# First loads, statistics and transposes of five phases moved into the phase ahead; rows kept in SBUF from the second feed-forward on

## The diff under test

A class for each kind of phase (`LocalStart`, `FfnStart`, `MixerStart`, `IntStart`) holds the phase's first tiles and the semaphores that they use; the phase ahead is handed this object as `following` and calls it in its own queues. Waiting for landed stores moves from a phase's end into the next phase's sync queue (`arrived.all`). The second feed-forward writes its rows to `kept.token_rows` instead of DRAM; the mixer and the integer feed-forward read and write them there. The feed-forwards are unrolled, and in the second one the output scaling moves from VectorE to ScalarE (`by_act`).

```diff
+class LocalStart:                      # tiles Hs, HT, Y lie in kept.rows
+    def load(self, sp):
+        for k in range(4):
+            for half in range(2):
+                sp.dma_start(self.Hs[:, k, cols], self.x_pad[0, ...]).then_inc(self.h_in[k], 16)
+    def turn(self, pe, bank):
+        pe.wait_ge(self.h_in[0], 32)
+        self.nc.tensor.transpose(bank[:, 0:P], self.Hs[:, 0, :], self.kept.ident[:, :]).then_inc(self.turned, 1)
+    def take(self, act, bank):
+        act.wait_ge(self.turned, 1)
+        self.nc.scalar.copy(self.HT[:, 0, :], bank[:, 0:P]).then_inc(self.ht_ready, 1)
...
 phase_project_norm, sync (phase_ffn does the same if its rows go to DRAM):
+                sp.wait_ge(stored[0], 16)
+                following.load(sp)
                 for j in range(2):
                     store(TURNS - 1, j)
-                for j in range(2):
-                    sp.wait_ge(stored[j], 16 * TURNS)
 ... tensor, scalar, last:
+                following.turn(pe, pH)
+                following.take(act, pH)
...
 phase_window_attention, sync:
-                for k in range(RING):
-                    load_h(Tile(None, k))
+                arrived.all(sp)
...
+                    if n == TILES - 4:
+                        for u in range(2):
+                            sp.wait_ge(stored[u], 16 * 4)
+                        following.load(sp)
-                for u in range(2):
-                    sp.wait_ge(stored[u], 16 * (TILES // 2))
 ... tensor, after the step of tile n:
+                    if n == TILES - 1:
+                        pe.wait_ge(spun, 2 * TILES)
+                        following.turn(pe, pQK[:, 0, :], ident)
 ... gpsimd:
+                    if n < TILES - 2:
+                        following.power(pool, n - (TILES - 4))
 ... vector, from tile TILES - 4 on:
+                    if TILES - 4 < n < TILES - 1:
+                        following.normalise(dve, n - (TILES - 3))
+                    if n < TILES - 2:
+                        following.take_stats(dve, n - (TILES - 4))
+                    if n == TILES - 1:
+                        following.take(dve, pQK[:, 0, :])
...
+class FfnStart:                        # load: chunks 0 and 1 of h and of the residuals
+    def take_stats(self, dve, n):
+        dve.wait_ge(self.h_in[n % 2], 32 * (n // 2 + 1))
...
+        norm_stats(...).then_inc(self.var_in, 1)
...
 phase_ffn, sync:
+                if ln:
+                    arrived.all(sp)
+                    for n in range(2, 4):
+                        start.load_h(sp, n)
 ... vector, step n:
+                        start.take(dve, pT[:, :], n + 1)
                     if ln and live(n + 2):
+                        start.take_stats(dve, n + 2)
                     if live(n):
                         for k in range(KT - 1):
                             hidden_features(k)
                     if ln and live(n + 2):
+                        start.normalise(dve, n + 2)
 ...
+                        if by_act:
+                            nc.vector.scalar_tensor_tensor(shift[:, v], mv[:, v, :, 0], -1.0, rstd[:, v], ...).then_inc(shift_out, 1)
 ... scalar, between the first and the second gate of step n + 2:
+                def norm(n):
+                    act.wait_ge(shift_out, n + 1)
+                    for t in range(CT):
+                        last = nc.scalar.activation(token_rows[:, n, t, :], Y[:, n % 2, t, :], ACT.Identity, ...)
+                    last.then_inc(done, 1)
...
+class MixerStart:                      # in the second feed-forward: chunks 0 and 1
+    def gpsimd(self, pool, n):
+        if n in (5, 6):
+            self.power(pool, n - 5)
+    def vector(self, dve, n, rows_ready):
+        if n in (6, 7):
+            self.shift_by(dve, n - 6)
+        if n in (5, 6):
+            dve.wait_ge(rows_ready, n - 4)
+            self.take_stats(dve, n - 5)
+    def scalar(self, act, n):
+        if n in (7, 8):
+            self.norm(act, n - 7)
...
 phase_l1_attention: no sync block; rows in and out are kept.token_rows; the engines no longer all
 wait for set_up at the start, only take_v, gather and take_mixed do; at the end:
+                following.turn_weights(pe, (pF[0], pF[1], pK))
+                following.turn(pe, pV, ident)
+                following.take_weights(dve, (pF[0], pF[1], pK))
+                following.take(dve, pV[:, :])
```

More of the change, by code:

```diff
@@ L98, in sems, with __init__, all @@
         return [self.sem(f"{name}{k}") for k in range(n)]
+class Landing:
+    def __init__(self, s, name, per):
+        self.sems, self.count = s.sems(name), 16 * per
+    def all(self, eng):
+        for sem in self.sems:
+            eng.wait_ge(sem, self.count)
 class Kept:
@@ L1184, in steps @@
                 step(Tile(None, n))
+                if lead:
+                    lead(n)
         def run(t, *ops):
@@ L1310, in take_h @@
                 def take_h(t):
+                    if t.turn is None and t.k == 0:
+                        return
                     act.wait_ge(turned, t.k + 1)
@@ new lines, in _, with __init__, rows, load_h @@
+                steps(dve, step, 3, 1, lead)
+class FfnStart:
+    def __init__(self, nc, s, room, h_pad, residuals, own, b2r):
+        self.nc, self.h_pad, self.residuals, self.own, self.b2r = nc, h_pad, residuals, own, b2r
+        self.room = room
+        self.h_in, self.x_in = s.sems("h_in"), s.sems("x_in")
+        self.mhalf_set, self.in_step, self.stats_passed = s.sem("mhalf_set"), s.sem("in_step"), s.sem("stats_passed")
+        self.var_in, self.rstd_in, self.h_normed, self.turned, self.ht_ready = (
+            s.sem(n) for n in ("var_in", "rstd_in", "h_normed", "turned", "ht_ready"))
+    @staticmethod
+    def rows(x, n):
+        return x.rearrange("b (c t p) d -> b c p t d", t=CT, p=P)[n // (S // CH), n % (S // CH)]
+    def load_h(self, sp, n):
+        if n >= 2:
+            sp.wait_ge(self.turned, n - 1)
+        for half in range(2):
+            cols = slice(half * D // 2, (half + 1) * D // 2)
+            sp.dma_start(self.room["H"][:, n % 2, :, cols], self.rows(self.h_pad[:, 1 - half:1 - half + S, cols], n))\
+                .then_inc(self.h_in[n % 2], 16)
+    def load_x(self, sp, n):
+        for r, x in enumerate(self.residuals):
+            sp.dma_start(self.room[f"X{r}"][:, n % 2], self.rows(x, n)).then_inc(self.x_in[n % 2], 16)
+    def load(self, sp):
+        for n in range(2):
+            self.load_h(sp, n)
+        for n in range(2):
+            self.load_x(sp, n)
+    def halves(self, pool):
+        self.nc.gpsimd.memset(self.room["mhalf"][:, :], -0.5).then_inc(self.mhalf_set, 1)
+        pool.wait_ge(self.mhalf_set, 1)
+    def power(self, pool, n):
+        r = self.room
+        pool.wait_ge(self.var_in, n + 1)
+        self.nc.gpsimd.tensor_tensor(r["rstd"][:, 0, n % 2], r["veps"][:, 0, n % 2], r["mhalf"][:, :], ALU.pow).then_inc(self.rstd_in, 1)
+    def take_stats(self, dve, n):
+        r = self.room
+        dve.wait_ge(self.h_in[n % 2], 32 * (n // 2 + 1))
+        if n > 0:
+            dve.wait_ge(self.h_normed, n)
+        st = Step(dve, self.in_step, 2, n, self.stats_passed)
+        norm_stats(self.nc, dve, st, r["stats"], r["mv"][:, 0, n % 2], r["veps"][:, 0, n % 2], r["H"][:, n % 2]).then_inc(self.var_in, 1)
+        st.end()
+    def normalise(self, dve, n):
+        r, u = self.room, n % 2
+        dve.wait_ge(self.rstd_in, n + 1)
+        for t in range(CT):
+            last = self.nc.vector.tensor_scalar(r["H"][:, u, t, :], r["H"][:, u, t, :], r["mv"][:, 0, u, t, 0:1], r["rstd"][:, 0, u, t:t + 1],
+                                                ALU.subtract, ALU.mult)
+        last.then_inc(self.h_normed, 1)
+    def turn(self, pe, bank, ident, n=0):
+        pe.wait_ge(self.h_normed, n + 1)
+        if n > 0:
+            pe.wait_ge(self.ht_ready, n)
+        for t in range(CT):
+            last = self.nc.tensor.transpose(bank[:, t * P:(t + 1) * P], self.room["H"][:, n % 2, t, :], ident[:, :])
+        last.then_inc(self.turned, 1)
+    def take(self, dve, bank, n=0):
+        dve.wait_ge(self.turned, n + 1)
+        k = 2 * (-(-HIDDEN // P))
+        self.nc.vector.tensor_scalar(self.room["HT"][:, n % 2, :], bank, self.own[:, k:k + 1], self.own[:, k + 1:k + 2], ALU.mult, ALU.add)\
+            .then_inc(self.ht_ready, 1)
@@ new lines, with __init__, turn_weights, take_weights @@
+class IntStart:
+    def __init__(self, nc, s, sems, kept, hidden):
+        self.nc, self.kept, self.hidden, self.KT = nc, kept, hidden, hidden // P
+        self.weights = {"wg": s.sb("wg", [P, hidden]), "wu": s.sb("wu", [P, hidden]), "wd": s.sb("wd", [P, self.KT, D])}
+        self.room = {"HT": s.sb("HT", [P, 2, CH])}
+        self.rows = kept.token_rows[:, :, :].rearrange("p (c t) d -> p c t d", t=CT)
+        self.weights_turned, self.weights_ready, self.turned, self.ht_ready = (
+            sems.sem(n) for n in ("weights_turned", "weights_ready", "turned", "ht_ready"))
```

(166 more changed lines are left out.)

353 lines of the change are left out of this document (186 added, 167 removed).

## What the kernel has to compute

```python
x = layernorm(x + attention16(x))                    # 16 heads of 8: projections, heads, output projection
for l in range(2):                                   # inside one block, x0 is its input
    h = shift_token(x)                               # half of the features from the row above
    q, k, v = heads(h @ wqkv[l])                     # 8 heads of 64; l2norm, scales, rotary
    x = x + local_attention(q, k, v) @ wo[l]         # window of 64
    h = norm(shift_token(x)) * lg[l] + lb[l]
    a, g = split(h @ w1[l] + b1[l])                  # 2 x 341
    x = x + (a * gelu(g)) @ w2[l] + b2[l]
x = layernorm(x0 + x)
x = layernorm(x + taylor_attention(norm(x) * ln_w + ln_b))   # 16 heads of 8, 1 + s + s*s/2
x = layernorm(x + (silu(x @ wg) * (x @ wu)) @ wd)            # integer weights / 127, hidden 384
```

## The kernel as it stood

| what | before |
|---|---|
| time, median of 3 runs | 1877.52 us (1877.05 to 1878.03) |
| profiled execution, its own time | 1877.34 us |
| its span | 1875.6 us |
| busy: PE / DVE / ACT / POOL | 1640.5 / 1455.1 / 1245.7 / 793.5 us |
| mean granted TensorE clock | 0.93 |

### Profiler output for the unedited kernel

The page is one execution under the profiler, slowest core; times in us unless marked ns, Lnnn a source line. Parts: engine busy times, 40 slices in busy tenths (PEclk is TensorE's granted clock), DMA queues, the critical chain, the costliest instruction groups (busy, mean ns, idle before and its releaser), DMA issues. The chain is left out here.

```text
span 1875.6 us, 42842 instructions
## 1 busy us (share of the span) xinstructions
PE 1640.5 (87%) x14858; PEld 823.0 (44%) x14858; DVE 1455.1 (78%) x2995; ACT 1245.7 (66%) x2532; POOL 793.5 (42%) x605
## 2 busy tenths in 40 slices
PE   6599999999999999389999959699999778599877
PEld 4123323222322322346666636366666545244445
DVE  6799999999999993679999946499989578333346
ACT  5188888888888888159888932288888711364421
POOL 4202211211211241468888812388888434544301
PEclk9589999999999999679999989899999989698889
DMA  5113110100000100301000012100000132100022
GB/s 170 53 35 121 31 39 23 29 19 19 19 19 24 29 4 2 92 14 27 21 21 25 19 46 76 34 19 26 21 21 25 27 80 80 54 12 13 12 84 62
DMA packets 136519, 72.49 MB, mean 39 GB/s; under 512 B 50690, under 2 KB 131260, under 8 KB 136124
## 3 DMA queue, kind: packets, MB, share of 16 engines
q1 hardware_dynamic: 134988, 69.54, 13.3%
q10 hardware_dynamic: 1392, 1.12, 0.2%
HBM read 49.37 MB, written 20.98 MB: 38 GB/s over the span
## 5 line engine op out<-in xcount | busy, mean ns | idle before, releaser
L928 DVE TENSOR_REDUCE hd_top<-hd_pX 128x1 f32<-128x512 f32 x1024 | 624.0, 683 | 31.7 <-PE hd_pX L772 31.7
L898 ACT ACTIVATE hd_E<-hd_pS 128x1024 f32<-128x1024 f32 x512 | 524.8, 1025 | 81.2 <-PE hd_pS L788 59.2
L772 PE MATMUL hd_pX<-l_K,l_Q 48*128 48x512 bf16 x1024 | 342.9, 396 | 26.0 <-DMA l_Q<-q_parts 21.4
L805 PE MATMUL hd_pO<-hd_E,l_V 128*32 128x256 f32 x4096 | 328.1, 392 | 18.0 <-ACT hd_O L873 17.8
L788 PE MATMUL hd_pS<-l_Q,l_K 50*128 50x512 bf16 x1024 | 310.7, 384 | 1.2 <-ACT hd_E L898 0.9
L720 POOL TENSOR_TENSOR hd_inv<-hd_OS,hd_minus 128x16 f32<-128x16 f32 x32 | 92.7, 2898 | 452.2 <-ACT hd_OS L886 440.0
L1341 ACT ACTIVATE w_pS<-w_pS,w_nb 128x128 f32<-128x128 f32 x512 | 178.4, 361 | 29.7 <-DVE w_nb L1428 29.6
L1375 POOL TENSOR_TENSOR w_C<-w_C,w_N 128x1024 f32<-128x1024 f32 x64 | 151.1, 2361 | 104.7 <-DVE w_N L1404 104.7
L1386 POOL TENSOR_TENSOR w_inv<-w_ss,w_mhalf 128x16 f32<-128x16 f32 x64 | 186.2, 2910 | 7.1
L805 PEld LDWEIGHTS hd_pO<-hd_E,l_V 128*32 128x32 f32 x4096 | 81.9, 108 | 171.6 <-issue 125.1
L1401 DVE TENSOR_TENSOR w_C<-w_pQK,early_tab 128x512 f32<-128x512 f32 x128 | 87.8, 686 | 75.2 <-ACT w_SQ L1319 75.2
(11 more groups left out here) (250 smaller groups left out, 2963.3 us busy)
## 6 DMA issues: line engine op xcount, KB each, us to landing
l_Q<-q_parts SPq DMA_DIRECT2D x192, 32.0 KB
l_K<-k_parts SPq DMA_DIRECT2D x168, 32.0 KB
m<-w_Y SPq DMA_DIRECT2D x64, 64.0 KB, 1.6
f_H<-m SPq DMA_DIRECT2D x32, 128.0 KB
f_X<-m SPq DMA_DIRECT2D x16, 256.0 KB, 3.1
q_parts<-pj_ptq SPq DMA_DIRECT2D x8, 384.0 KB, 2.5
k_parts<-pj_ptk SPq DMA_DIRECT2D x8, 384.0 KB
pj_X<-in_L_attn_embedding_dram SPq DMA_DIRECT2D x8, 256.0 KB, 3.2
```

What stands on the lines that cost most here:

```text
L772: nc.tensor.matmul(px[:, :], Q[m.j][rows, m.z, b, t * P:(t + 1) * P], K[m.j][rows, b, k * 512:(k + 1) * 512], start=True, stop=True).then_ ...
L805: last = nc.tensor.matmul(pO[VW * b:VW * b + VW, cols], V[n.j][:, b * NT + g, :], E[g % SLOTS][:, b, cols], start=(g == 0 and half == 0), ...
L898: nc.scalar.activation(E[g % SLOTS][:, 2 * k:2 * k + 2, :], pS[k][:, :, :], ACT.Exp).then_inc(exped[k], 1)
L928: nc.vector.tensor_reduce(top2[m.z][:, ROW_ORDER[q], k:k + 1], pX[slot][:, :], AX.X, ALU.max).then_inc(topped, 1)
```

## Expected

The prediction took the seams between phases, where nothing is saturated, as the place of gain, and VectorE to bound the second feed-forward. Savings 5.5 + 5 + 7 + 12.5 + 20 + 4 = 54 us, less 5, gave 1828.5 us, range 1812 to 1845.

## Timing with the edit

The kernel now needs 2.7% less time.

The kernel with the change takes 1827.95 us (median of 4 runs, 1825.60 to 1828.19) against 1877.53 us before: ratio 0.9729, 95% interval 0.9716 to 0.9742, which is 49.6 us less. The profiled execution took 1825.60 us itself, the fastest of the four, with a span of 1823.8 us.

A forecast was written before the change was run, and what follows sets the result against it.

The forecast's parts named there:

- The main mechanism: At the seams between phases nothing is saturated; store, wait, barriers and load leave gaps that starting the next phase early shortens.
- The four seams without a feed-forward's normalisation behind them: Ahead of second and first local attention, integer feed-forward and mixer: 5.5, 5, 7 and 12.5 us saved.
- The two seams from attention to feed-forward: Some 16 us lie open; VectorE must fit moved work into the attention's tail, loads still wait: 10 us saved each.
- The second feed-forward: Bound by VectorE; output scaling moves to ScalarE, about 1 us per chunk, mixer's first statistics come in: 4 us saved.
- The 4 us that the forecast leaves for the mixer's statistics: In the second feed-forward, the mixer's first statistics offset part of the scaling's gain of about 1 us per chunk.
- The 5 us taken off for new waits: Across the kernel, new waits in the in-order queues take 5 us off the summed saving of 54 us.
- The forecast's way to end slower: VectorE stalls in attention tails, table swaps cost each of 24 chunks 0.5 us, seams gain nothing: about 1890 us; slower 0.02.

## Looking back

### Why the prediction was right

Main cause: each phase used to begin with a chain of store, wait, barriers, load, statistics and transposes in which TensorE stood still, and the change lets the first part of the next phase run under the phase ahead. The six seams, from a phase's last projection to the next phase's first, fell from 95.7 to 37.7 us. With only these early starts undone, and the rows still in SBUF, the kernel took 1860.44 us instead of 1827.95, 32.5 us more, and the seams were 86.2 us again. The main mechanism was forecast as it came. That the sum, 1828.5 us, came within 0.6 us of the measurement is luck: two of its terms were off by about 4 us each in opposite directions, and by the spans of the profiled executions the kernel got 51.8 us shorter, where 49 were forecast.

- The four seams without a feed-forward's normalisation behind them (5.5, 5, 7 and 12.5 us forecast, 30 in all) lost 5.1, 5.0, 6.8 and 13.3 us, 30.2 in all. The method, to read the gap between the last useful operation and the first projection and to leave room for a barrier, held. The barrier was given 1.5 us; from the last operation to the first projection behind it, it left 1.95 us ahead of the second attention and 1.5 us ahead of the mixer.
- The two seams from attention to feed-forward were put at 10 us each, with the cost in VectorE's tail counted in. They lost 13.9 us each, and the tails ahead of them, from the last query and key projection to the last output projection, grew from 27.3 and 27.4 us to 33.1 and 33.0: 16.4 us saved instead of 20. This is the first mis-sized term. The moved work is 5.8 us of VectorE a tail (1.4 us of statistics twice, 1.1 us of normalising twice, 0.8 us of scaling). In the first tail 5.0 us of it stand ahead of the last tiles' reductions, which start up to 6.0 us later; so the tail seems to be a chain through VectorE there, though VectorE is busy for only 22.0 of its 33.1 us. That is read from the timelines and not tried by itself. With the early starts undone the tails were 27.3 and 27.4 us as before. That GpSimd computes the norm factor of the second prepared chunk ahead of its scaling of the last tile is not the cause: with this one step later the tails were 32.1 and 35.0 us.
- The second feed-forward was put at 4 us, by a scaling of about 1 us per chunk on VectorE less the mixer's statistics. It lost 8.0 us: the second mis-sized term. The scaling was priced as it runs undisturbed. The row of 1.11 us for four operations, from which the prediction worked, is the last chunk's, beside which GpSimd does nothing; over all chunks the 32 operations took 772 ns each before, because GpSimd's two additions to the rows start at the same moment. With the scaling back on VectorE the phase took 87.2 us instead of 75.7, and with the additions left out too the operations fell from 780 to 344 ns and the phase to 72.8 us. For the other chunks ScalarE's scaling frees VectorE of 3.14 - 1.22 = 1.9 us each. The 4 us that the forecast leaves for the mixer's statistics were too much as well: the early starts cost the phase 2.4 us (75.7 against 73.3 us without them).
- The 5 us taken off for new waits: outside seams, tails and the second feed-forward the kernel grew by 2.8 us. Whether new waits are what it is made of is not shown.
- The forecast's way to end slower, stalls in the attention tails and an activation table swapped in every chunk, came only as the longer tails. ScalarE's scaling did not swap tables: one table load of 1.28 us stands in the whole second feed-forward.
- The rest of the change is the smaller part. With the early starts undone, seams are 86.2 us against 95.7 before, and 5.9 us of these 9.5 lie ahead of the mixer and of the integer feed-forward, where no rows go through DRAM any more. Not waiting for the stores at a phase's end is a part by itself: with that wait put back, and the early starts left in, the four seams behind a store grew by 7.4 us.

### What to carry to other kernels

Price a phase boundary by the gap between the last useful operation and the first main operation, and cut it by starting the next phase's load, statistics and transposes in the phase ahead; what stays is the barrier, here 1.5 to 2 us. That engines look idle in a pipeline's tail does not make work moved there free: here each tail grew by 5.6 to 5.8 us with 5.8 us of VectorE work moved into it. Before pricing an operation that moves off VectorE, look at what GpSimd starts at the same moment, and take a row from the middle of the phase, not its last: here eight times 1.11 us of undisturbed scaling, 8.9 us, shortened the phase by 11.5 us when it left.

### What the runs showed of the hardware

A VectorE operation on SBUF operands can be held for as long as a GpSimd operation runs. Four scalings of 128 x 128 took 3.14 us beside two GpSimd additions of 1.26 and 1.27 us, and 1.1 us without; a VectorE operation on 128 x 4 took 1.22 us beside one addition, 0.16 us without; and leaving the additions out brought the mean of the scalings from 780 to 344 ns. A memset on GpSimd does it too. At the start of the mixer, with the change, an operation that takes 0.17 us elsewhere lasts until the memset's end:

```profile
1569.66 3.51 POOL L2010 MEMSET la_VA<- 128x4096 f32 x1
...
1570.71 2.49 DVE L411 TENSOR_SCALAR kept_veps<-kept_mv 128x4 f32<-128x4 f32 x1
```

Not every pair does it. Four statistics of VectorE that began 0.59 us into a GpSimd addition of 1.27 us took 0.86 us, as elsewhere. And four normalisations, the same operation on the same shape as the scalings, took the undisturbed 1.11 us although they began (1078.97) 0.9 us before a GpSimd power operation of 3.00 us (x to the power of -0.5) had ended (1079.88).

The Trainium skill, page "SBUF — State Buffer", section "SBUF: two separate sides", says that VectorE and GpSimd share one pair of ports under an exclusive lock: on VectorE's side it concerns operations in a 2-port performance mode or with two SBUF inputs, and whichever of the two engines starts first holds it for the whole instruction. For the additions and the memset the traces agree: the operation on 128 x 4 ends with the first addition, the row of four scalings 0.59 us behind the second, the operation beside the memset with the memset. For the power operation they do not: the normalisations beside it were not held, and there the measurement decides. Which of the two conditions each operation of VectorE meets is not shown here.

The wait for a phase's last store is not hidden behind its barriers: with that wait put back at the end of the phases, the four seams behind a store grew by 1.6 to 2.3 us each.
